# Layer 1 of a two-layer model: four scatters in flight, transposes ahead of the second products, last tiles mixed later

## The edit

1. The 32 scatters take four semaphores in turn, and scatter i waits until scatter i - 4 has landed. What waited for the one token of the scatters waits for the last four.
2. In expert e, block `blk` of expert e + 1's rows is transposed ahead of the second products of block `blk`, no longer behind them. The second products no longer wait at their head for the last GELU and all four `w2` pieces: in block 0, half 0, each matmul waits for its own chunk of `hTe`, and every fourth for its own piece.
3. The last two tiles of the expert mix (`gate_step`) come behind output tiles 2 and 4, no longer ahead of output tiles 0 and 1.

```diff
+            k_scs = []
             for tc in range(NT):
                 after(G, k_tl[tc // 4])
-                for ps in (ps1, ps2):
-                    k_sc = done_by(G.indirect_dma_start(
+                for n, ps in enumerate((ps1, ps2)):
+                    i = 2 * tc + n
+                    if i >= 4:
+                        after(G, k_scs[i - 4])
+                    k_scs.append(done_by(G.indirect_dma_start(
                         out=xs_h.ap(), out_offset=bass.IndirectOffsetOnAxis(ps[:, tc:tc + 1], 0),
                         in_=tall[:, tc * D:(tc + 1) * D], in_offset=None,
-                        bounds_check=last_slot, oob_is_err=False), p.scs, 16)
+                        bounds_check=last_slot, oob_is_err=False), p.scs[i % 4], 16))
+            k_sc = k_scs[-4:]
...
-                after(T, k_h[e])
-                for q in range(4):
-                    after(T, piece_tok[e * 8 + 4 + q])
                 for blk in range(NBLK):
+                    if e + 1 < NE:
+                        turn_rows(e + 1, blk)
+                        load_rows()
                     o_ = ost[ost_n[0] % 2]
                     k_o_free = k_o.get(ost_n[0] - 2)
                     for half in range(2):
                         b = 4 + (blk % 2) * 2 + half
                         after(T, k_mm2.get(b))
                         for hc in range(16):
+                            if blk == 0 and half == 0:
+                                after(T, k_hc[hc])
+                                if hc % 4 == 0:
+                                    after(T, piece_tok[e * 8 + 4 + hc // 4])
                             inst = T.matmul(
...
-                    if e + 1 < NE:
-                        turn_rows(e + 1, blk)
-                        load_rows()
...
             for tc in range(NT):
                 r = tc % 4
                 load_x(tc + 3)
-                if tc < 2:
-                    gate_step()
                 gate_silu(tc + 2)
...
                 k_st[tc] = done_by(Y.dma_start(out=o_h.ap()[tc * 128:(tc + 1) * 128, :],
                                                in_=ot[r][:]), p.fin[r], 16)
+                if tc in (2, 4):
+                    gate_step()
```

More of the change, by code:

```diff
@@ L96 @@
              "gw3", "gpd", "sac", "sb2", "ted", "ved", "sed", "std0", "std1",
-             "stx0", "stx1", "pod", "scs", "zfs", "lxc", "bvs", "xls", "sls",
+             "stx0", "stx1", "pod", "zfs", "lxc", "bvs", "xls", "sls",
              "wdl", "tls", "zls", "zst", "tst", "tris", "obrs"]
-SEM_GROUPS = {"rings": 8, "wfs": 4, "wfr": 4, "ows": 2, "xts": 8, "xrs": 3, "b2s": 2, "oss": 2, "gas": 4,
+SEM_GROUPS = {"rings": 8, "wfs": 4, "wfr": 4, "scs": 4, "ows": 2, "xts": 8, "xrs": 3, "b2s": 2, "oss": 2, "gas": 4,
               "fin": 4, "wqs": 10, "lxs": 5, "lxg": 4, "wls": 3, "wss": 2, "sos": 2, "wgs": 6,
@@ L641, in load_rows @@
                 e, blk = blocks[k]
-                after(Y, xrow_free.get(k % 3), *((k_sc, ab_tok[3, 2]) if k < 3 else ()))
+                after(Y, xrow_free.get(k % 3), *((*k_sc, ab_tok[3, 2]) if k < 3 else ()))
                 s0 = e * CAP + blk * 128
@@ L665, in load_b2 @@
             def load_b2(e):
-                after(Y, b2_free.get(e - 2), k_sc if e < 2 else None)
+                after(Y, b2_free.get(e - 2), *(k_sc if e < 2 else ()))
                 k_b2[e] = done_by(Y.dma_start(
@@ L696, in rest @@
                 load_piece()
-            k_h = {}
+            k_hc = {}
             k_mm2 = {}
@@ L726, in rest @@
                         load_piece()
-                    after(A, k_mm, k_sc if e == 0 and hc == 0 else None)
-                    k_bank[b] = k_bank[b + 1] = k_h[e] = done_by(A.activation(
+                    after(A, k_mm, *(k_sc if e == 0 and hc == 0 else ()))
+                    k_bank[b] = k_bank[b + 1] = k_hc[hc] = done_by(A.activation(
                         hTe[:, hc * CAP:(hc + 1) * CAP].rearrange("p (n c) -> p n c", n=2),
@@ L750, in rest @@
                         if half == 0:
-                            after(V, k_o_free, k_sc if e == 0 and blk == 0 else None)
+                            after(V, k_o_free, *(k_sc if e == 0 and blk == 0 else ()))
                         k_mm2[b] = done_by(V.tensor_tensor(
```

## What the kernel has to compute

```python
xn = _layernorm(x)
# s: gated recurrence over the tokens
a = sigmoid(rmsnorm(xn) @ A_w.T + A_b);  b = rmsnorm(xn) @ B_w.T
c = sigmoid(rmsnorm(xn) @ C_w.T);        d = sigmoid(rmsnorm(xn) @ D_w.T)
s = (c * scan(a, d * b)) @ out_w.T + out_b + xn
# g: top-2 of 8 experts, hidden size 2048
t = rmsnorm(xn) * norm_weight
scores, idx = top_k(t @ gate_w.T, 2);    w = softmax(scores)
g = xn + sum over the token's two experts of w * (gelu(t @ W1.T + B1) @ W2.T + B2)
x = x + s * silu(g)
```

## Where the time went without the edit

| what | value |
|---|---|
| time, median of 3 runs | 2311.34 us (2305.06 to 2320.47) |
| profiled execution: time; span of the slowest core (core 0) | 2322.72 us; 2321.1 us |
| spans of the 8 cores | 2284.0 to 2321.1 us |
| TensorE matmul busy, share of the span | 1969.2 us, 85% |
| first scatter starts, last scatter starts | 1411.9 us, 1452.6 us |
| TensorE busy from 1412 to 1460 us; granted clock there | 21.0 of 48 us; 0.71 |
| first transpose of expert 0's rows; its first products start | 1502.8 us; 1513.8 us |
| one expert, from first products to the next one's | about 75 us |
| `w1T` piece of the ring, median from issue to landing | 27.3 us |
| gathers `e_gb` in the chain, wait for landing | 5.1 to 18.6 us |
| output tiles of TensorE in the chain, start of the unbroken stretch | 2253.9 us |

### Profiler output for the unedited kernel

How to read it: one execution, slowest core, us unless ns; L and a number is a source line. 1 busy time by engine, 2 the same in 40 slices (tenths; PEclk the granted TensorE clock), 3 DMA queues, 4 the chain that set the end, 5 groups by cost and what they waited for, 6 DMA issues and landing times.

```text
span 2321.1 us, 34630 instructions; the slowest of 8 cores (2284.0 to 2321.1 us)
## 1 busy us (share of the span) xinstructions
PE 1969.2 (85%) x11184; PEld 968.5 (42%) x11184; DVE 1193.3 (51%) x1511; ACT 1047.3 (45%) x1489; POOL 862.0 (37%) x460
## 2 busy tenths in 40 slices
PE   5677888888776899898898785999999999999977
PEld 2333333333322344444444332456556555554432
DVE  3668677777661777777777662400110011014875
ACT  3546677878884345544444430332212221222443
POOL 2334454555550466666666535000000100001235
PEclk9889899889888999999999997899999999999999
DMA  9423233333464123323212377397899888965876
GB/s 178 115 82 123 82 123 101 107 96 105 147 241 139 37 97 119 117 97 108 83 64 73 132 183 259 75 163 154 164 175 185 158 179 167 177 145 205 279 211 214
DMA packets 162404, 328.47 MB, mean 142 GB/s; under 512 B 11824, under 2 KB 82736, under 8 KB 160816
## 3 DMA queue, kind: packets, MB, share of 16 engines
q1 hardware_dynamic: 91952, 213.61, 27.7%
q0 software_dynamic: 69408, 101.04, 25.9%
q10 hardware_dynamic: 864, 11.53, 1.5%
HBM read 311.30 MB, written 90.70 MB: 173 GB/s over the span
## 4 chain that ended last, share of the span: by engine, by line
PE 49%; DVE 11%; issue 10%; DMA 10%; ACT 8%; DVEq 7%; POOL 2%; another core or an unknown queue 2%; SPq 1%; ACTq 0%; POOLq 0%
PE psum L742 12%; PE psum L718 10%; PE psum L445 4%; PE psum L1486 4%; PE psum L1144 4%; DVE a_qb L1249 3%; PE psum L1536 3%; PE psum L1679 2%; DMA e_gb<-os,k_ps 2%; PE psum L1170 2%; PE psum L895 2%; DVE a_sc L1229 2%; DMA a_wT<-wqkvT 2%; DVEq L1248 2%; PE psum L1631 2%
## 5 line engine op out<-in xcount | busy, mean ns | idle before, releaser
L1264 POOL TENSOR_TENSOR a_qb<-a_qb,a_cq 128x1024 f32<-128x1024 f32 (+2 forms) x116 | 278.7, 2403 | 560.7 <-DVE a_qb L1262 558.0
L1631 PE MATMUL psum<-a_wg,a_xqT 128*128 128x512 bf16 (+1 forms) x1536 | 328.3, 368 | 67.9 <-DVE a_qb L1644 40.0
L1549 ACT ACTIVATE a_es<-psum 128x1024 bf16<-128x1024 f32 (+1 forms) x320 | 281.1, 890 | 118.5 <-PE psum L1542 70.1
L752 DVE TENSOR_TENSOR e_ost<-psum,e_b2b 128x512 f32<-128x512 f32 x80 | 55.3, 691 | 517.9 <-PE psum L742 514.8
L742 PE MATMUL psum<-e_ring,e_hTe 128*128 128x512 bf16 x1280 | 283.7, 380 | 13.9 <-ACT e_hTe L728 10.9
L718 PE MATMUL psum<-e_xTe,e_ring 128*128 128x320 bf16 x2048 | 279.6, 299 | 13.2 <-ACT e_xTe L658 12.9
L1266 POOL TENSOR_TENSOR a_cq<-a_qb,a_sc 128x1024 bf16<-128x1024 f32 (+2 forms) x116 | 282.7, 2437 | 16.6
L1249 DVE TENSOR_TENSOR a_qb<-a_qb,a_sc 128x1024 f32<-128x1024 f32 (+2 forms) x116 | 254.6, 2195 | 9.0 <-issue 0.4
L1631 PEld LDWEIGHTS psum<-a_wg,a_xqT 128*128 128x128 bf16 x1536 | 145.7, 99 | 233.1 <-issue 99.0
L718 PEld LDWEIGHTS psum<-e_xTe,e_ring 128*128 128x128 bf16 x2048 | 199.7, 98 | 91.8 <-issue 14.7
L1253 ACT ACTIVATE a_cq<-a_qb 128x1024 bf16<-128x1024 f32 (+2 forms) x116 | 130.8, 1128 | 196.0 <-DVE a_qb L1249 129.0
(11 more groups left out here) (179 smaller groups left out, 2446.4 us busy)
## 6 DMA issues: line engine op xcount, KB each, us to landing
e_ring<-w1T POOLq DMA_DIRECT2D x32, 1024.0 KB, 27.3
e_ring<-w2T POOLq DMA_DIRECT2D x32, 1024.0 KB, 23.1
a_qb<-wgu SPq DMA_DIRECT2D x44, 512.0 KB, 4.0
os<-e_ost SPq DMA_DIRECT2D x40, 512.0 KB, 4.5
wg_img<-a_wst SPq DMA_DIRECT2D x44, 256.0 KB, 2.2
xs<-a_zt SPq DMA_DIRECT2D x8, 1280.0 KB, 7.4
e_xrow<-xs SPq DMA_DIRECT2D x40, 256.0 KB, 6.2
s<-a_so SPq DMA_DIRECT2D x64, 128.0 KB, 2.4
```

The source lines that it names most:

```text
L1264: k = done_by(G.tensor_tensor(q_, q_, c_, ALU.subtract), p.pod)
L1549: k_exp[u] = done_by(A.activation(strided_ap(es[u % 3], off, [[512, 2], [1, 512 - off]]), AP(pb.tensor, pb.offset + off, [list(pb.ap[0]), ...
L1631: inst = T.matmul(pq[b + half][:, 0:w], xqT[t % 2][:, j * 128:(j + 1) * 128], strided_ap(wg, (2 * i0 + half) * D + j * 128, [[2 * D, n], [ ...
```

## Forecast, written ahead of the run

The prediction took layer 1 to be bound by TensorE, so removed idle time of TensorE counts: 20 us at the scatters, 21 us in the experts and 8 us at the output tiles sum to 49 us, giving 2262 us, range 2238 to 2292 us.

## Timing with the edit

New time over old: 0.9842, so faster.

The kernel after takes 2275.15 us (median of 4 runs) where the kernel before takes 2309.51 us (median of 4): the ratio is 0.9842, with a 95% interval of 0.9807 to 0.9878, so it is faster by 1.6%, some 36 us. The profiled executions lie further apart than that, 2322.72 us before, longer than any of the four times, and 2269.74 us after, within 0.4 us of the shortest. Ratios leave out executions in which a die ran at a lower granted clock; the quoted medians still hold them.

What follows compares the result with a forecast made beforehand.

Steps and rivals of the forecast that it cites:

- the scatters' term: Layer 1, while the 32 scatters are issued: four in flight end TensorE's idle time, up to 30 us, counted as 20 us.
- the part in the experts: TensorE's waits for copies of the last transposed blocks (12.9 us) and last GELUs (10.9 us) go: 21 us counted.
- The late mixes: Before output tile 1 or 2, TensorE waits 9.9 us where VectorE mixes ahead of freeing banks: 8 us counted.
- The way in which the change could have ended slower: Four scatters need 18.6 us to land, 32 last 149 us, expert 0 starts 74 us later: 2356 us; slower by over 1%: 0.04.

## Looking back

### Why the prediction was right, term by term

The forecast was 2262 us with a range of 2238 to 2292 us, and 49 us saved; 2275 us and about 36 us came out. The direction and the range held, but the three terms were each off, and in part it was luck that the sum held: the 20 us counted for the scatters rested on a reading that the runs do not bear out, and one term that was too small and a wide range made up for it. Without the scatters' term the sum would have been 29 us.

**The main cause is the part in the experts, and it was undersized.** With the transposes ahead of the second products and the waits by chunk and piece, and nothing else, the kernel took 0.9885 of the time before (0.9826 to 0.9944), that is 26.6 us of the 36. In the whole change the stage of the eight experts fell from 598.4 to 571.6 us on average and by 25 to 30 us on each core. I had read two waits of TensorE from the profile, 12.9 us for the copies of transposed blocks and 10.9 us for the last GELUs, 23.8 us together, and counted 21, since the weight pieces might give something back. Nothing came back: of the two waits 1.7 us were left, at expert 0, and the wait for a piece, 3.0 us on core 0 before, was 1.8 us on core 7 after. Another 2.6 us (26.8 less the 24.2 us by which the idle time fell) lie in TensorE's busy time, not in a wait. The 256 first products of an expert behind such a wait took 34.95 us from first to last where they took 34.77 without it, and the first block of second products 7.07 in place of 6.91. Over some 15 waits that is about 2.5 us, so each wait cost some 0.17 us more than its idle time; three cores before also spent 3.4 us of the stage at a granted clock of 0.5. With the finer waits alone the stage was 14.8 us shorter, and the order of the transposes on top of them brought 12.0 us. Every core has this gain, so that it does not matter which core ends last; that fits the 26.6 us by which the time fell with this part alone, though the interval is wide (13 to 40 us).

**The scatters were the largest term of the sum's uncertainty, and my reading of them was wrong in its extent.** While the scatters are issued, TensorE stood idle for 27 us on the slowest core before. I took that as a property of the kernel: that 32 scatters in flight hold up other traffic, and four in flight end it, worth up to 30 us and 20 after the later end of the scatters. Where I read that ScalarE stood still for 20 us on something outside the core's own engines, it waited for a group of TensorE's matmuls that had ended 30 us before, and whose signal came late. Two facts speak against the remedy. First, the wait for four hardly ever acts: on the cores that were not held up before, between two and three scatters were in flight on average and six at most (issue included), with no wait at all, and the stage took 69.5 to 72.4 us there, as long as on the free cores of the kernel after (69.6 to 72.6 us). With the limit in, GpSimd waited for landings for only 2 to 4 us. Second, with four in flight and nothing else changed, six of eight cores were still held up, two of them for 27 and 31 us, and the time was 0.9961 of before (0.9913 to 1.0009); in the whole change with only the late mixes put back, two cores were held up for 30 and 31 us. With the limit taken out of the whole change it was 0.9897 (0.9853 to 0.9941) against 0.9842 for all three parts. Both differences are 0.4 to 0.6% in favour of the limit, about 10 us, and neither is clear of zero. That is the most that I can say for it: it may shorten the hold-up, it does not end it. At least half of the 20 us I counted is then missing from the sum.

With a limit of two no core waited in the recurrence, in the one execution profiled. But then the scatters take 63.6 us in place of 47.5, and TensorE waits 12 to 18 us for the first expert's rows on all eight cores; the ratio, 0.9807 (0.9756 to 0.9859), is not apart from that of four. The prediction had this price right in kind (the scatters must end before expert 0 can start) and put it at four in flight, where the last scatter was only 5 us later than before.

Which cores are held up differs between the kernels: cores 0 to 3 before, cores 4 to 7 after. It is not pure chance from one execution to the next. By the spans of the executions that count in the ratios, cores 0 to 3 took longer in 18 of 19 executions of the kernel before (by 8 to 44 us between the medians of the two dies), and cores 4 to 7 in three of three of the kernel after (by 11 to 21 us). A profile of the slowest core shows the hold-up by its very choice. Reading one quiet core beside it would have shown that the scatters in flight could not be the whole cause.

**The late mixes were read too large by a factor of about two.** I gave the whole wait of 9.9 us for the first banks of the output tiles to the two mixes (expert outputs gathered and combined on VectorE) ahead of them and counted 8 us. The output tiles became 4.1 us shorter (91.4 to 87.3 us), and with the mixes put back they took 91.8 us. Of the mixes in front of the first bank that came free only the second was one that moved; the earlier one, and the gathers that it waits for (9.6 us in one place), belong to the recurrence and stayed. With it gone TensorE still waited 3.1 us at the same place, and the late mixes cost it another 1.1 us behind the fifth output tile, where one half of a mix took 3.2 us in place of 1.3 beside GpSimd.

**The way in which the change could have ended slower did not occur.** It needed four scatters to take 18.6 us to land. The last scatter started 45.8 to 49.0 us after the first, by core, where 4 per 18.6 us would have given 149 us.

**The gap between the sum and the time.** In the two profiled executions the slowest cores differ by 53 us: 28.9 from the experts, 13.2 from the scatters, 4.9 from the output tiles, 4.2 in the second half of the recurrence, 2.2 ahead of the first scatter. The medians differ by 34 us; the profiled execution before was longer than all four that were timed, and how large the hold-up is differs from one execution to the next. A single pair of profiles would have made the forecast of 49 us look exact.

### What to carry to other kernels

A consumer that waits for the last of its producers at its head can take the first chunk at once, and a short independent operation ahead of the long one hides the hand-over of another engine; here these two took 24 us of TensorE's waits out of 598, and such waits can be summed from the profile at full value if every core has them. A wait that the slowest of eight cores shows should be looked for on the others before it is given a cause: what comes and goes with the die is worth a fraction of what one trace says. And a wait that ends last is owed to everything that stands in the engine's order ahead of it, so moving one piece of it wins only up to the next.

### What the runs showed of the hardware that I had not expected

- While scatters were issued every 1.4 to 1.5 us on average (32 in 42.2 us before, in 47.5 us after), TensorE's signals reached ScalarE up to 30 us late, on four cores of one die or on these and two of the other, while TensorE went on computing and ScalarE's own signals took about 0.1 us. On these cores, and hardly on others, the trace lost semaphore records: 43 to 252 of 512 landings left on held-up cores, 494 to 512 on the free ones, in seven of the kernels profiled. With a scatter every 2 us (two in flight) no matmul of the recurrence was held up, though four cores still lost a third of the records.
- The DMA work does not tell these cores apart. From the first to the last scatter before, a packet took 120 to 124 ns on the held-up cores and 121 to 123 ns on the free ones.
- Whether the number in flight, the rate of issue or the trace itself, whose records are lost at the same time, causes it, stays open. No run varied the rate with the number in flight kept, and none ran without a trace to compare with.
- Granted clock: the hold-up costs more than its idle time. After its idle stretches on core 0 before, TensorE's groups of eight matmuls ran at a granted clock of 0.50 (1.2 GHz; 3.3 and 3.6 us for eight), and from 1462.9 us on at 1.00 (2.4 GHz; 0.22 us each).
- The granted clock also fell without idle time. Before, the second half of the recurrence took 122 us on cores 4 to 7, with TensorE busy throughout and a mean granted clock of 0.90 on core 5, where core 0 was granted 1.00 and was busy for 110.5 us.
